# One float32 matmul in place of three split ones: expert layer 2 and the scan stage of a macaron block

## The chip, the cores and the metric

The kernel runs on the 8 cores of one Trainium2 chip, with the same program on every core. The metric is the device time in microseconds of the slowest core, taken as the median of several runs. The profile is one execution, read on its slowest core (core 2).

## What is computed

```python
x = x + 0.5 * ffn(layernorm(x))     # expert network
x = x + attn(layernorm(x))          # gated linear scan
x = x + 0.5 * ffn(layernorm(x))     # the same expert network again

def ffn(x):                         # all 4 experts run on every token, D = 256
    scores = x @ gate_W + gate_b;  two best experts, softmax over the two
    h = relu(layernorm(x @ W1[e] + b1[e], g1[e], be1[e]))
    y = layernorm(h @ W2[e] + b2[e], g2[e], be2[e])
    return x + sum of the two chosen y, weighted

def attn(x):                        # rms norm with gamma first, then
    q, k, v, g = x @ wq, x @ wk, x @ wv, x @ wg;  a = complex(x @ wa)
    a = sigmoid(|a|) * exp(i * phase(a))
    s[t] = a[t] * s[t-1] + k[t] * v[t]      # complex scan over 1024 tokens
    return (q * real(s) * silu(g)) @ wo
```

All arrays are float32; there are 4 sequences of 1024 tokens.

## The kernel before

Two cores share a sequence. Each core holds a whole sequence of 1024 tokens as four pairs of 128 tokens each ("blocks" 0 to 3 of 256 tokens): the first half of the sequence, or zeros, and the half that it owns (`FIRST_OWN` is 2). The first expert network runs on all four blocks (runs r = 0 to 3), the scan stage on blocks b = 0 to 3 with queries and outputs for blocks 2 and 3 alone, and the second expert network on the two own blocks (runs 4 and 5). Tokens lie on the partitions, except for transposed copies.

Every engine has its own list of calls, written out by hand at the end of the file (`@block.sync`, `gpsimd`, `tensor`, `scalar`, `vector`, lines 1068 to 1710). Each engine works its list strictly in that order; semaphores with counts hold it where it depends on another one. So the three stages overlap: the TensorE list, for instance, mixes layer 2 of runs 2 and 3 with the projections of block 0.

A step of an expert run goes so. VectorE normalises x (`norm_x`), TensorE transposes it (`x_transpose`), ScalarE takes the high part (`x_high`), VectorE the low part (`x_low`). TensorE forms the gate scores and layer 1 (`layer1`, four calls a run, each of 128 tokens and two experts, 512 columns wide). ScalarE sums squares (`squares_a`), and ScalarE and VectorE scale the result out of PSUM (`norm01`, `norm23`). TensorE transposes it (`h_transpose`), ScalarE applies relu with scale and bias (`relu`) and writes `hT32`. VectorE rounds that into `hT[0]` (`h_high`), VectorE or GpSimd writes the rest into `hT[1]` (`h_low`). TensorE does layer 2 (`layer2`, four calls a run of two experts and 128 tokens), ScalarE sums squares, VectorE multiplies by g2 (`scale_z`), and GpSimd or VectorE adds the weighted experts into x (`mix_on_pool`, `mix_on_vector`).

The scan stage transposes the normalised block (`z_transpose`), splits it into `zT` high and low (`z_high` on ScalarE, `z_low` on VectorE), and projects it with seven weights (`project_ar`, `ai`, `k`, `v`, `g`, `q`, and `out_product` with wo, whose operand is split by `y_high` and `y_low`). The rest is elementwise work and scans on VectorE, with help from ScalarE and GpSimd.

The matmul operands have the type `float32r` (F32R), which TensorE takes in reduced precision. To keep precision each operand is held as a high part, rounded to that type, and a low part, the remainder; `exact_product` (line 243) issues three matmuls for one product: high times high, high times low, low times high. The weights are split at the start: W1 and W2 are first centred (the mean over the outputs is taken off) by `weights_high` and `weights_low`, and the seven scan weights are copied and split by `scan_weights_high` on ScalarE and `scan_weights_low` on GpSimd out of buffers in which they were loaded. Transposes are plain float32 matmuls with an identity. `keep_busy` (line 263) issues eight matmuls of zeros where TensorE would stand idle.

Of the kernel before, what the change touches and what calls it, by code (L numbers as in the profile page):

```python
# [31 lines left out]
P = 128  # L32
D = 256
KT = D // P
E = 4
# [32 lines left out]
def macaron_kernel(nc, x_in, carry, gamma, wq, wk, wv, wa, wg, wo, gate_W, gate_b,  # L68
# [4 lines left out]
    with ExitStack() as ctx:  # L73
# [17 lines left out]
        w2 = sbr("w2", [P, KT, E * D])  # L91
# [6 lines left out]
        wp = {n: sbr(f"w_{n}", [P, KT, D]) for n in names}  # L98
# [17 lines left out]
        shared = [sb(f"shared{i}", [P, 2 * E * D]) for i in range(5)]  # L116
# [31 lines left out]
        hT32 = shared[4][:].rearrange("p (e t) -> p e t", e=E)  # L148
        hT = sbr("hT", [P, E, KT * PT])


        be2_raw = shared[4][0:3 * E, 0:D]
        w_raw = [shared[i][:].rearrange("p (k f) -> p k f", k=KT) for i in range(2)]
# [20 lines left out]
        wp_raw = dict(zip(names, (b[1].rearrange("p (k f) -> p k f", k=KT)  # L174
                                  for b in (sqa, sqb, mag, phi, flip, kvb, kvc))))
# [5 lines left out]
        w_high = [sem(f"w{layer + 1}_high") for layer in range(2)]  # L181
# [4 lines left out]
        aw_loaded, aw_ready, aw_high = sem("aw_loaded"), sem("aw_ready"), sem("aw_high")  # L186
# [7 lines left out]
            "wtr", "wev", "rmm", "radd", "l1", "sq", "rstd", "norm01", "norm23", "tr", "relu", "hhi", "l2", "zsq", "zstd", "zfree", "alpha")}  # L194
        A = {n: sem(f"at_{n}") for n in (
            "ln", "lnact", "z", "ztr", "zev", "zlo", "p_ar", "p_ai", "p_k", "p_v", "p_g", "p_q", "ar_sq", "ai_sq",
            "flip", "im", "k", "kv", "gate", "qsg", "lnm", "mag", "lnd", "rec", "angle", "decay",
            "turn", "frac", "turned", "sin", "fabs", "cos", "scan", "state", "yhi", "wo", "xadd")}

        low_done = [[sem(f"ffn_low_{r}_{eh}") for eh in range(2)] for r in range(RUNS)]  # L200
        mix = [[sem(f"ffn_mix_{r}_{j}") for j in range(2)] for r in range(RUNS)]
        gated_done, y_done = ([sem(f"at_{n}{b}") for b in range(BLOCKS - FIRST_OWN)] for n in ("gated_", "y_"))
# [97 lines left out]
        def gate_scores(pe, r):  # L300
# [7 lines left out]
            if r == BLOCKS:  # L308
                pe.wait_ge(A["zlo"], BLOCKS)
# [174 lines left out]
        def h_high(dve, r, e):  # L484

            dve.wait_ge(S["relu"], r * 8 + 2 * e + 2)
            dve.tensor_copy(hT[0][:, e, :], hT32[:, e, :]).then_inc(S["hhi"], 1)  # L487
# [1256 lines left out]
```

## Time and profile before

| | us |
|---|---|
| median of 3 runs | 230.0 |
| lowest and highest | 228.91, 230.27 |
| span of the profiled execution, slowest core | 229.3 |
| spans of all eight cores | 223.3 to 229.3 |
| busy: VectorE, TensorE, ScalarE, GpSimd | 191.9, 183.0, 152.0, 91.5 |

The profiled execution's own time is its span from the first to the last instruction of the slowest core, 229.3 us; the runs are timed around the whole execution. PE is TensorE, PEld its weight loads, DVE VectorE, ACT ScalarE, POOL GpSimd. The busy time of a matmul contains its latency, so successive matmuls overlap, and only the distance of their starts tells how fast they stream. A wait names the engine and line that ended it. In a row of a stretch the busy times stand in the order PE, PEld, DVE, ACT, POOL, and the clock behind them is the mean granted one as a share of 2.4 GHz.

### The profile page before, as it was taken

To read this page: it belongs to the slowest core of one execution; us is meant where nothing else is said; L and a number is where in the kernel's file an instruction comes from. 1 tells how busy PE (TensorE), PEld (TensorE's weight loads), DVE (VectorE), ACT (ScalarE), POOL (GpSimd) and SP (SyncE) were. 2 spreads that over 40 slices of the span, in tenths; PEclk is the share of its full clock that TensorE was granted. 3 is DMA by queue.
4 is the path that set the end of the run, shared out by engine and by line. 5 is a ranking of instruction groups with operands and counts; after the bars stand their busy time and mean duration, and the time that the engine had idled before them with its cause. 6 is when DMAs were issued, how large, how long until landed. Compare 5 with 4: busy or idle time off the path is not lost.

```text
span 229.3 us, 3541 instructions; the slowest of 8 cores (223.3 to 229.3 us)
## 1 busy us (share of the span) xinstructions
PE 183.0 (80%) x1113; PEld 145.3 (63%) x1113; DVE 191.9 (84%) x424; ACT 152.0 (66%) x459; POOL 91.5 (40%) x104
## 2 busy tenths in 40 slices
PE   5269679899899899898999564691296999999790
PEld 3256357577767577786888454691285867668580
DVE  3288749798998999999999988999999776856985
ACT  3362568876986798697967759467560246788742
POOL 6600000136587518169849640452405310000991
PEclk9958775999999999999999999798578899999978
DMA  5589400000000000000000000000000000000002
GB/s 149 132 222 324 144 1 3 0 0 0 3 0 3 3 0 0 1 3 0 1 3 0 1 3 0 0 0 0 0 3 0 0 1 0 4 0 0 3 23 69
DMA packets 6650, 6.30 MB, mean 27 GB/s; under 512 B 1066, under 2 KB 6504, under 8 KB 6632
## 3 DMA queue, kind: packets, MB, share of 16 engines
q1 hardware_dynamic: 6520, 6.06, 9.2%
q8 instruction: 9, 0.15, 0.3%
q14 instruction: 9, 0.07, 0.1%
q10 hardware_dynamic: 16, 0.01, 0.0%
q0 software_dynamic: 96, 0.01, 0.0%
HBM read 5.54 MB, written 0.52 MB: 26 GB/s over the span
## 4 chain that ended last, share of the span: by engine, by line
DVE 34%; PE 20%; issue 4%; ACT 3%; DVEq 1%; ACTq 0%
PE bank L246 6%; DVE x L541 5%; PE bank L247 4%; PE bank L248 4%; DVE kvb L803 4%; DVE phi L781 3%; DVE kvc L803 3%; DVE shared L508 2%; PE bank L373 2%; DVE sqa L776 2%; DVE phi L788 2%; DVE hT_hi L487 2%; DVE hT_lo L491 1%; DVE sqa L786 1%; ACT junk L573 1%
## 5 line engine op out<-in xcount | busy, mean ns | idle before, releaser
L573 ACT ACTIVATE junk<-bank 128x256 bf16<-128x256 f32 x96 | 35.9, 383 | 21.1 <-PE bank L338 13.0
L246 PE MATMUL bank<-w_hi,hT_hi 128*128 128x256 f32 x96 | 30.0, 313 | 0.0
L247 PE MATMUL bank<-w_lo,hT_hi 128*128 128x256 f32 x96 | 27.3, 285 | 0.0
L248 PE MATMUL bank<-w_hi,hT_lo 128*128 128x256 f32 x96 | 27.3, 285 | 0.0
L246 PE MATMUL bank<-w_hi,xT_hi 128*128 128x512 f32 x48 | 22.8, 475 | 3.5 <-ACT shared L590 3.5
L266 PE MATMUL bank<-zeros 128*128 128x256 bf16 x160 | 22.9, 307 | 2.4 <-POOL zeros L1120 2.4
L602 ACT ACTIVATE shared<-bank,cols 128x256 f32<-128x256 f32 x48 | 23.8, 566 | 1.2 <-PE bank L373 1.1
L246 PEld LDWEIGHTS bank<-w_hi,hT_hi 128*128 128x128 f32 x96 | 18.5, 193 | 6.1 <-issue 6.1
L626 POOL TENSOR_TENSOR shared<-shared,alpha 128x256 f32<-128x256 f32 x7 | 5.6, 801 | 40.0 <-DVE alpha L531 36.2
L266 PEld LDWEIGHTS bank<-zeros 128*128 128x128 bf16 x160 | 17.0, 110 | 6.1 <-POOL zeros L1120 2.4
L247 PE MATMUL bank<-w_lo,xT_hi 128*128 128x512 f32 x48 | 20.0, 417 | 0.0
L248 PE MATMUL bank<-w_hi,xT_lo 128*128 128x512 f32 x48 | 19.9, 415 | 0.0
L573 ACT ACTIVATION_READ_ACCUMULATOR junk<-bank 128x1 f32 x96 | 19.7, 205 | 0.0
L247 PEld LDWEIGHTS bank<-w_lo,hT_hi 128*128 128x128 f32 x96 | 18.6, 194 | 0.0
L248 PEld LDWEIGHTS bank<-w_hi,hT_lo 128*128 128x128 f32 x96 | 18.6, 194 | 0.0
L508 DVE TENSOR_TENSOR shared<-bank,g2b 128x512 f32<-128x512 f32 x24 | 16.1, 683 | 2.5 <-ACT junk L573 2.4
L541 DVE SCALAR_TENSOR_TENSOR x<-shared,alpha,x 128x256 f32<-128x256 f32 x20 | 14.9, 745 | 1.1
L1064 POOL TENSOR_TENSOR w_ar_lo<-sqa,w_ar_hi 128x512 fp32r<-128x512 f32 x1 | 1.6, 1603 | 35.4 <-ACT w_ar_hi L1060 35.4
L481 DVE TENSOR_SCALAR shared<-bank,r_a 128x256 f32<-128x256 f32 x24 | 10.5, 478 | 5.7 <-ACT r_a L550 5.6
L246 PEld LDWEIGHTS bank<-w_hi,xT_hi 128*128 128x128 f32 x48 | 9.8, 204 | 8.5 <-issue 5.3
L373 PE MATMUL bank<-ident,shared 128*128 128x128 f32 x96 | 14.4, 289 | 0.0
L487 DVE CAST hT_hi<-shared 128x512 fp32r<-128x512 f32 x24 | 12.3, 524 | 1.8 <-ACT shared L602 1.7
(223 smaller groups left out, 571.0 us busy)
## 6 DMA issues: line engine op xcount, KB each, us to landing
shared<-in_L_ffn_W SPq DMA_DIRECT2D x8, 256.0 KB, 4.9
x<-in_x SPq DMA_DIRECT2D x4, 256.0 KB, 7.0
g2b<-in_L_ffn_g SPq DMA_DIRECT2D x1, 512.0 KB, 7.0
out_x<-x SPq DMA_DIRECT2D x4, 128.0 KB, 1.7
sqa<-in_L_attn_wa SPq DMA_DIRECT2D x1, 256.0 KB, 6.2
sqb<-in_L_attn_wa SPq DMA_DIRECT2D x1, 256.0 KB, 6.5
mag<-in_L_attn_wk SPq DMA_DIRECT2D x1, 256.0 KB, 6.7
phi<-in_L_attn_wv SPq DMA_DIRECT2D x1, 256.0 KB, 6.5
```

Source lines behind the costliest of these rows:

```text
L246: pe.matmul(out, lh, rh, start=first, stop=False, skip_group_check=True)
L247: pe.matmul(out, lh, rl, start=False, stop=False, skip_group_check=True)
L248: return pe.matmul(out, ll, rh, start=False, stop=last, skip_group_check=True)
L266: pe.matmul(bank[:, 0:PT], zeros[:, 0:P], zeros[:], start=True, stop=True, skip_group_check=True)
L373: m = pe.transpose(bank[:, h * PT + j * P:h * PT + (j + 1) * P], hn[r % 2][:, j, e * D + h * P:e * D + (h + 1) * P], ident[:])
L481: dve.tensor_scalar(hn[r % 2][:, j, e * D:(e + 1) * D], L1B[1][:, (e - 2) * D:(e - 1) * D], r_a[:, e:e + 1], None, ALU.mult).then_inc(S["n ...
L487: dve.tensor_copy(hT[0][:, e, :], hT32[:, e, :]).then_inc(S["hhi"], 1)
L508: dve.tensor_tensor(u[r % 2][:, j, at], ZB[n % 2][:], g2b[:, at], ALU.mult).then_inc(S["zfree"], 1)
L541: m = dve.scalar_tensor_tensor(xs, u[r % 2][:, j, e * D:(e + 1) * D], alpha[r % 2][:, j, e:e + 1], xs, ALU.mult, ALU.add)
L573: act.activation(junk[:, to + e, :], bank[:, e * D:(e + 1) * D], ACT.Square, accum_out=sums[:, e:e + 1]).then_inc(signal, 1)
L602: act.activation(hT32[:, e, h * PT:(h + 1) * PT], TB[e % 2][:, h * PT:(h + 1) * PT], ACT.Relu, scale=cols[:, n:n + 1], bias=cols[:, 8 + n: ...
L803: dve.tensor_tensor_scan(v[s][:, at], mag[s][:, at], v[s][:, at], start, ALU.mult, ALU.add)\
```

## The change

Layer 2 of the experts and all products of the scan stage use plain float32 operands and one matmul each instead of three. The operands of the gate scores, of layer 1 and of the be2 product stay split.

- `h_high`, `h_low`, `z_low`, `y_high`, `y_low`, `scan_weights_high` and `scan_weights_low` go, with their calls and semaphores. `z_high` is now `z_evict` and writes float32. `out_product` reads the gated result itself.
- ScalarE's relu writes float32 into `hT`, of which there are now two buffers, one for even and one for odd runs; it waits for layer 2 of the run two before, and no longer for be2 to be split.
- W2 is loaded into `w2` and centred there in place by `weights_high`; `weights_low` is left for W1 alone. The scan weights are loaded into `wp[n]` directly. be2 is loaded into a tile of its own.

```diff
-        w2 = sbr("w2", [P, KT, E * D])
+        w2 = sb("w2", [P, KT, E * D])
-        wp = {n: sbr(f"w_{n}", [P, KT, D]) for n in names}
+        wp = {n: sb(f"w_{n}", [P, KT, D]) for n in names}
...
-        hT = sbr("hT", [P, E, KT * PT])
+        hT = [sb(f"hT{i}", [P, E, KT * PT]) for i in range(2)]
-        zT = [sbr(f"zT{i}", [P, KT, PT]) for i in range(2)]
-        yT = sbr("yT", [P, KT, PT])
+        zT = [sb(f"zT{i}", [P, KT, PT]) for i in range(2)]
...
         def layer2(pe, r, n):
             if j == 0:
-                pe.wait_ge(low_done[r][eh], 2)
+                pe.wait_ge(S["relu"], r * 8 + 4 * (eh + 1))
...
-                    m = exact_product(pe, bank[:, (e % 2) * D:(e % 2 + 1) * D], part(hT, slice(None), e, tok),
-                                      part(w2, slice(None), h, slice(e * D, (e + 1) * D)), False,
-                                      e % 2 == 1 and h == KT - 1)
+                    m = pe.matmul(bank[:, (e % 2) * D:(e % 2 + 1) * D], hT[r % 2][:, e, tok],
+                                  w2[:, h, e * D:(e + 1) * D], start=False,
+                                  stop=e % 2 == 1 and h == KT - 1, skip_group_check=True)
...
         def norm01(act, r, j):
-            if r < 2 and j == 0:
+            if r == 0 and j == 0:
                 for eh in range(2):
-                    act.wait_ge(w_ready[r][eh], 2 * KT)
+                    act.wait_ge(w_ready[0][eh], 2 * KT)
...
         def relu(act, r, e):
             if r == 0 and e == 0:
                 act.wait_ge(cols_ok, 1)
-                act.wait_ge(be2_ready, 4)
             act.wait_ge(S["tr"], r * 4 + e + 1)
-            if r > 0:
-                act.wait_ge(low_done[r - 1][e // 2], 2)
+            if r > 1:
+                act.wait_ge(S["l2"], (r - 2) * 4 + 2 * (e // 2 + 1))
...
         def project(pe, n, b):
             for h in range(KT):
                 for k in range(KT):
-                    m = exact_product(pe, scan_bank(n, b)[:, h * PT:(h + 1) * PT],
-                                      part(wp[n], slice(None), k, slice(h * P, (h + 1) * P)),
-                                      part(zT[b % 2], slice(None), k), h == 0 and k == 0, h == KT - 1 and k == KT - 1)
+                    m = pe.matmul(scan_bank(n, b)[:, h * PT:(h + 1) * PT], wp[n][:, k, h * P:(h + 1) * P],
+                                  zT[b % 2][:, k], start=h == 0 and k == 0, stop=h == KT - 1 and k == KT - 1,
+                                  skip_group_check=True)
...
         def project_ar(pe, b):
             if b == 0:
-                pe.wait_ge(aw_ready, len(names))
-            pe.wait_ge(A["zlo"], b + 1)
+                pe.wait_ge(aw_loaded, 16 * len(names))
+            pe.wait_ge(A["zev"], KT * (b + 1))
...
         def out_product(pe, b):
-            pe.wait_ge(y_done[b - FIRST_OWN], 1)
+            pe.wait_ge(gated_done[b - FIRST_OWN], 1)
...
-                    m = exact_product(pe, scan_bank("o", b)[:, j * D:(j + 1) * D],
-                                      part(yT, slice(None), k, slice(j * P, (j + 1) * P)),
-                                      part(wp["o"], slice(None), k),
-                                      j == 0 and k == 0, j == 1 and k == KT - 1)
+                    m = pe.matmul(scan_bank("o", b)[:, j * D:(j + 1) * D],
+                                  kvc[b % 2][:, k * PT + j * P:k * PT + (j + 1) * P], wp["o"][:, k],
+                                  start=j == 0 and k == 0, stop=j == 1 and k == KT - 1, skip_group_check=True)
...
         def weights_high(act, layer, eh):
-                act.activation((w1, w2)[layer][0][at], w_raw[layer][at], ACT.Identity, bias=mean).then_inc(w_high[layer], 1)
+                if layer == 0:
+                    act.activation(w1[0][at], w1_raw[at], ACT.Identity, bias=mean).then_inc(w1_high, 1)
+                else:
+                    act.activation(w2[at], w2[at], ACT.Identity, bias=mean).then_inc(w_ready[1][eh], 1)
```

In the list of VectorE 24 calls of `h_high`, 17 of `h_low`, 4 of `z_low`, 2 of `y_high` and the 2 of `weights_low` for W2 are struck, in GpSimd's 7 of `h_low`, 7 of `scan_weights_low` and 2 of `y_low`, in ScalarE's 7 of `scan_weights_high`. Nothing else in the lists moves.

## Rows read from the trace of the kernel before

**Rows 1.** The page's busy line: busy us (share of the span) xinstructions.

```profile
PE 183.0 (80%) x1113; PEld 145.3 (63%) x1113; DVE 191.9 (84%) x424; ACT 152.0 (66%) x459; POOL 91.5 (40%) x104
```

**Rows 2.** Stretches: length, busy us of each engine (xinstructions), clock, DMA share, GB/s.

```profile
0.00:43.60 43.60, 30.81 (x132) 21.38 (x132) 27.98 (x92) 23.19 (x78) 7.21 (x23) 0.80 0.46 128
43.60:118.00 74.40, 71.13 (x458) 56.46 (x458) 70.00 (x151) 60.25 (x207) 42.89 (x44) 1.00 0.01 1
118.00:176.10 58.10, 35.91 (x269) 32.77 (x268) 55.27 (x87) 37.71 (x60) 25.67 (x22) 0.88 0.00 1
176.10:212.00 35.90, 34.85 (x199) 26.65 (x200) 25.16 (x71) 22.35 (x81) 4.00 (x3) 0.95 0.00 1
```

**Rows 3.** TensorE in order of time: start us, us, line, operation, tiles.

```profile
112.59 0.38 PE L246 MATMUL bank<-w_hi,hT_hi 128*128 128x256 f32 x1
...
114.10 0.28 PE L246 MATMUL bank<-zT_hi,w_k_hi 128*128 128x256 f32 x1
...
116.98 1.05 PE L266 MATMUL bank<-zeros 128*128 128x256 bf16 x8
```

**Rows 4.** TensorE's waits, 43.6 to 118 us: us in total, times, longest.

```profile
PE bank L390 <- DVE shared L508: 2.6, 3, 1.0
PE bank L246 <- ACT shared L590: 1.0, 1, 1.0
PE bank L246 <- DVE flip L758: 0.6, 1, 0.6
```

**Rows 5.** TensorE in order of time, layer 1.

```profile
195.28 0.40 PE L246 MATMUL bank<-w_hi,xT_hi 128*128 128x512 f32 x1
195.51 0.39 PE L247 MATMUL bank<-w_lo,xT_hi 128*128 128x512 f32 x1
```

**Rows 6.** TensorE in order of time, gate scores.

```profile
193.21 0.25 PE L314 MATMUL bank<-gw,xT_hi 128*128 128x8 f32 x1
193.32 0.25 PE L316 MATMUL bank<-gw,xT_lo 128*128 128x4 f32 x1
```

**Rows 7.** VectorE's instructions by line: busy us, mean ns, idle before.

```profile
L491 DVE TENSOR_TENSOR hT_lo<-shared,hT_hi 128x512 fp32r<-128x512 f32 x17 | 12.8, 762 | 0.2
L487 DVE CAST hT_hi<-shared 128x512 fp32r<-128x512 f32 x24 | 12.3, 524 | 1.8 <-ACT shared L602 1.7
...
L1008 DVE SCALAR_TENSOR_TENSOR w_lo<-shared,wmeans,w_hi 128x256 fp32r<-128x256 f32 x16 | 6.6, 480 | 0.1
...
L751 DVE SCALAR_TENSOR_TENSOR zT_lo<-bank,cols,zT_hi 128x256 fp32r<-128x256 f32 x8 | 3.5, 473 | 0.0
```

**Rows 8.** The same by line, from 43.6 to 118 us.

```profile
L487 DVE CAST hT_hi<-shared 128x512 fp32r<-128x512 f32 x15 | 8.5, 582 | 0.2 <-ACT shared L602 0.2
L491 DVE TENSOR_TENSOR hT_lo<-shared,hT_hi 128x512 fp32r<-128x512 f32 x9 | 7.1, 801 | 0.0
```

**Rows 9.** VectorE in order of time, the copies of imaginary parts.

```profile
118.30 0.68 DVE L764 COPY sil<-bank 128x512 f32<-128x512 f32 x1
...
138.70 0.69 DVE L764 COPY sil<-bank 128x512 f32<-128x512 f32 x1 [0.58 <-PE bank L248]
```

**Rows 10.** TensorE's waits, 118 us to the end.

```profile
PE bank L653 <- DVE z L744: 3.0, 2, 2.6
PE bank L246 <- DVE zT_lo L751: 2.5, 2, 2.1
...
PE bank L390 <- DVE shared L508: 0.9, 1, 0.9
...
PE bank L246 <- ACT shared L590: 0.5, 1, 0.5
PE bank L390 <- DVE hT_lo L491: 0.4, 1, 0.4
```

**Rows 11.** TensorE in order of time, block 3's q projection and gate behind it.

```profile
176.90 0.56 PE L246 MATMUL bank<-zT_hi,w_q_hi 128*128 128x256 f32 x1
...
179.57 0.17 PE L314 MATMUL bank<-gw,xT_hi 128*128 128x8 f32 x1
```

More of the change, by code:

```diff
@@ L113, in macaron_kernel @@
         wmeans = sb("wmeans", [P, 2, 2, KT * 2])
-        shared = [sb(f"shared{i}", [P, 2 * E * D]) for i in range(5)]
+        shared = [sb(f"shared{i}", [P, 2 * E * D]) for i in range(4)]
+        be2_raw = sb("be2_raw", [3 * E, D])[:]
         st_x = sb("st_x", [P, 2, 6])
@@ L147, in macaron_kernel @@
         u = [shared[2 + i][:].rearrange("p (j f) -> p j f", j=2) for i in range(2)]
-        hT32 = shared[4][:].rearrange("p (e t) -> p e t", e=E)
-        hT = sbr("hT", [P, E, KT * PT])
-        be2_raw = shared[4][0:3 * E, 0:D]
-        w_raw = [shared[i][:].rearrange("p (k f) -> p k f", k=KT) for i in range(2)]
+        hT = [sb(f"hT{i}", [P, E, KT * PT]) for i in range(2)]
+        w1_raw = shared[0][:].rearrange("p (k f) -> p k f", k=KT)
         st_t = sb("st_t", [P, 2, 6])
@@ L180, in macaron_kernel @@
                              for what in ("loaded", "ready"))
-        w_high = [sem(f"w{layer + 1}_high") for layer in range(2)]
+        w1_high = sem("w1_high")
         prep = [[sem(f"w{layer + 1}_means{eh}") for eh in range(2)] for layer in range(2)]
@@ L745, in norm_t @@
                                   ALU.subtract, ALU.mult).then_inc(A["z"], 1)
-        def z_low(dve, b):
-            dve.wait_ge(A["zev"], KT * (b + 1))
-            hi, lo = zT[b % 2]
-            for k in range(KT):
-                m = dve.scalar_tensor_tensor(lo[:, k], scan_bank("z", b)[:, k * PT:(k + 1) * PT], cols[:, 16 + k:17 + k],
-                                             hi[:, k].bitcast(F32), ALU.mult, ALU.subtract)
-            m.then_inc(A["zlo"], 1)
         def left(dve, b):
@@ L975, in weight_means @@
             c = Chain(dve, prep[layer][eh], KT + 1, 0)
-            raw, wmean = experts(w_raw[layer], eh), wmeans[:, layer, eh, :]
+            raw, wmean = experts((w1_raw, w2)[layer], eh), wmeans[:, layer, eh, :]
             dve.wait_ge(w_loaded[layer][eh], 16 * 2)
@@ L1001, in weights_high, with weights_low @@
             for at, mean in weight_rows(layer, eh):
-                act.activation((w1, w2)[layer][0][at], w_raw[layer][at], ACT.Identity, bias=mean).then_inc(w_high[layer], 1)
-        def weights_low(dve, layer, eh):
-            hi, lo = (w1, w2)[layer]
-            dve.wait_ge(w_high[layer], 2 * KT * (eh + 1))
-            for at, mean in weight_rows(layer, eh):
-                dve.scalar_tensor_tensor(lo[at], w_raw[layer][at], mean, hi[at].bitcast(F32), ALU.add, ALU.subtract)\
-                   .then_inc(w_ready[layer][eh], 1)
+                if layer == 0:
+                    act.activation(w1[0][at], w1_raw[at], ACT.Identity, bias=mean).then_inc(w1_high, 1)
+                else:
+                    act.activation(w2[at], w2[at], ACT.Identity, bias=mean).then_inc(w_ready[1][eh], 1)
+        def weights_low(dve, eh):
+            hi, lo = w1
+            dve.wait_ge(w1_high, 2 * KT * (eh + 1))
+            for at, mean in weight_rows(0, eh):
+                dve.scalar_tensor_tensor(lo[at], w1_raw[at], mean, hi[at].bitcast(F32), ALU.add, ALU.subtract)\
+                   .then_inc(w_ready[0][eh], 1)
         def rows_transpose(pe):
@@ L1075, in load_w @@
                 for e in (2 * eh, 2 * eh + 1):
[L1076 removed]
+                    sp.dma_start((w1_raw, w2)[layer][:, :, e * D:(e + 1) * D],
                                  (W1, W2)[layer][e].rearrange("(k p) f -> p k f", p=P)).then_inc(w_loaded[layer][eh], 16)
```

137 lines of the change are left out of this document (19 added, 118 removed).

## The prediction

> **What bounds the kernel now.** I read the page's busy line first, then the busy time by stretch, TensorE's waits, its instructions in order of time, and VectorE's. The busy line [rows 1] has VectorE at 84% and TensorE at 80%: neither is the bound by that alone. The table by stretch [rows 2] parts the span. Up to 43.6 us TensorE has 30.8 us of work at a mean clock of 0.80, waiting for loads, statistics and first evictions. From 43.6 to 118 us (most of the first expert network, and seven projections between) TensorE is busy 71.1 of 74.4 us, VectorE 70.0, ScalarE 60.3. From 118 to 176 us (the scans) it is VectorE, 55.3 of 58.1; from 176 to 212 us (the second expert network) TensorE again, 34.9 of 35.9. The rest is a chain through all of them.
>
> A matmul's busy time holds latency too, so I go by starts. Behind its bias matmul a layer 2 call issues twelve matmuls: from 112.59 to 114.10, 1.51 us, of which about 0.11 is the start. The two projections behind it issue 24 in 2.88 us, 0.12 apart, and nothing stands between [rows 3]. From 43.6 to 118 us TensorE waits 4.2 us in all: 2.6 for VectorE's scaling of layer 2 (L508), 1.0 for ScalarE, 0.6 for VectorE's flip [rows 4]. So of two nearly full engines TensorE is the tighter: what VectorE sheds returns at most 3.2 us here, and what TensorE gets beyond that shows.
>
> **What one unsplit product costs.** No row has a plain float32 matmul other than transposes. From below: one pass, 0.12 us [rows 3]. From above: the kernel forms three of the four cross products of high and low parts; one instruction that multiplies whole numbers must cover the fourth too. Four passes of 256 columns are what two matmuls of 512 columns stream, and these start 0.23 us apart [rows 5]: 0.47 us, an estimate. Upper end: 0.11 more for a load that nothing covers (the gate's matmuls of 4 and 8 columns start 0.11 apart [rows 6]), 0.58. Three passes now take 0.35 in layer 2 and 0.36 in a projection. I take **0.47**, near the upper end, because the kernel's own split says that a reduced pass loses the low part. A layer 2 call grows by 4 x 0.12 = 0.47 us, a projection by 0.44; ends -0.94 and +0.91.
>
> The Trainium skill prices it as well: FP8 and Floating Point Precision, TensorE Precision Notes, has true float32 as four passes of the array, by which the sum below would stand; no row here shows it.
>
> **What is removed.** On VectorE [rows 7]: 24 high copies of h, 12.3 us; 17 low parts of h, 12.8; 8 low parts of z, 3.5; half of the 16 low parts of weights, 3.3; two copies of y of the kind of L487, 1.0. That is 32.9 us. On GpSimd 7 low parts each of h and of the scan weights and 2 of y, on ScalarE seven copies of scan weights: no matmul from 43.6 us on waited for GpSimd but the out products, and ScalarE has slack under TensorE [rows 2]; I give both 0. Nothing is added but a second buffer of h and a tile of its own for be2. The DMAs keep number, size and order and only change target; the scan weights' consumer, the first projection, comes some 60 us behind their issue, 0. ScalarE's first relu loses its wait for be2, which had been there for microseconds, 0. SyncE's and GpSimd's queues keep their order.
>
> **The sum**, against this execution's own 229.3 us:
> 1. To 43.6 us: 0. VectorE loses 3.3 us of weight work, covered by TensorE's layer 1 at the low clock; the wait at 43.6 is for ScalarE's norm behind layer 1. Ends -0.5 and 0.
> 2. 43.6 to 118: 16 layer 2 calls and 7 projections, 16 x 0.47 + 7 x 0.44 = +10.6 on TensorE. The waits for VectorE go, -3.2: it sheds 8.5 + 7.1 here [rows 8]. Net +7.4, and block 1's imaginary projection ends at 124.4 instead of 117.0 [rows 3].
> 3. Next late: VectorE's copy of that projection, at 118.30 [rows 9], 1.3 us behind the product. It comes at 124.5, +6.2, and VectorE, which had run without a break, now waits ahead of it.
> 4. 118 to 138.5: VectorE sheds two low parts of z, 1.8. But from block 1's imaginary part to block 3's TensorE takes 21.5 us, of which 5.5 are waits (the first two of [rows 10]) and 16.0 work in eight projections; with 8 x 0.44 that is 19.5, so block 3's ends at 143.9. VectorE's copy of it, at 138.70 after a wait of 0.58 for it [rows 9], starts at 144.0. In all **+5.3**.
> 5. 138.5 to 176: VectorE without a break but for one copy of y, -0.5. In all **+4.8**.
> 6. Block 3's q projection stands ahead of gate and layer 1 and runs at 1.2 GHz: 12 matmuls in 2.67 us [rows 11]; 16 passes for 12 are +0.9.
> 7. 186 to 212: four layer 2 calls of run 4 in a queue without gaps, 4 x 0.47 = +1.9. The last out product's +0.47 falls into TensorE's wait of 0.5 for ScalarE [rows 10], 0.
> 8. The end: run 5's layer 2 waits 0.4 us for a low part and 0.9 for a scaling that stands behind four more splits [rows 10]; I give back 0.9. Its second call is longer by 0.5 on the path; the two behind it are covered by VectorE's mixing.
> Sum: 4.8 + 0.9 + 1.9 - 0.9 + 0.5 = +7.2, so 236.5. The median of the runs, 230.0, lies 0.7 above this execution: **237 us**. At 0.43 a product step 2 is +3.7 and the end about 233; at 0.58 it is +18 and the end near 250.
>
> **Rivals.**
> A. *Two passes or fewer; faster.* The product takes 0.23, one 512-column matmul [rows 5]. It is decided on TensorE between 43.6 and 118: the sign turns where 92 products x (T - 0.35) make 3.2, at T = 0.385. At 0.23 TensorE sheds 11 us and its waits, but ScalarE with 60.3 of 74.4 [rows 2] lets no more than some 8 show; the scans give 2.3, the second network 3: 217 us. For it: the price is unseen. Against: the fourth cross product. With a single pass the other two engines bound and it is little less. Chance 0.15.
>
> The Trainium skill has a sentence for this rival: Perfetto Trace Analysis, Engine Utilization, halves the output rate for a mode of low and high float32 parts, which would be two passes and the 217; no row here shows it.
>
> B. *Relief and load cancel; no change.* The product is 0.40 to 0.43, or the start gaps of TensorE's calls (0.11 each in rows 3) shrink with fewer instructions. 229 to 233. For: VectorE is nearly as full as TensorE. Against: the waits are 4.2 us and not more. Chance 0.15.
> C. *Loads in the open*, 0.58 a product, 250 us. Against: each load hides under the matmul before it today [rows 3]. Chance 0.06.
> D. *Shorter latency wins though the product costs 0.47.* Layer 2 may start 1.2 us sooner behind its relu; if TensorE's order could use it in each of six runs that is 7 us, 229. Against: between 43.6 and 118 no wait is for a low part [rows 4]. Chance 0.04.
> The forecast keeps 0.60.
>
> **How the numbers follow.** A measurement here tells about 1%, 2.3 us, from no change. Faster: A and a part of D, 0.18. Same: most of B and D, 0.13. Slower: the forecast, C and the rest of B, 0.69. The forecast's own range is 233 to 242 (0.43 to 0.50 a product). To leave out no more than 2 in 10 it reaches over B and D down to 227, and up to 243; A and C stay out.
>
> **What would show it.** Right: products that start 0.45 to 0.48 apart; VectorE busy near 160 us and waiting for TensorE between 60 and 125; block 1's imaginary copy at 124 to 126, block 3's at 143 to 145; TensorE's waits in its first full stage near 1 us. Wrong: products closer than 0.385 (A), that stage grown by under 2 us with products of 0.47 (B, D), or gaps of 0.1 at each load (C).

## The result and the profile after

The changed kernel takes **231.6 us** (median of 20 runs) against 230.2 us for the kernel before (20 runs, the same chip): ratio 1.0053, 95% interval 1.0038 to 1.0067. Forecast were 237 us. By the ratio it is slower by 1.2 us and not by 7. The interval leaves out 1, but this is less than the 1% that the prediction counted as telling from no change. The time lies below the forecast's own 233 to 242 us, inside its wider 227 to 243, and in the range of rival B. Times are medians of all executions; those that the chip disturbed are left out of this ratio and of all below, and the profiled execution of e5 is such a one.

The page's busy line of the changed kernel and two of its groups:

```profile
span 228.5 us, 3083 instructions; the slowest of 8 cores (222.8 to 228.5 us)
...
PE 195.1 (85%) x929; PEld 144.7 (63%) x929; DVE 151.7 (66%) x365; ACT 149.0 (65%) x452; POOL 66.0 (29%) x88
...
L390 PE MATMUL bank<-w,hT 128*128 128x256 f32 x192 | 47.9, 392 | 0.0
...
L643 PE MATMUL bank<-zT,w_k 128*128 128x256 f32 x32 | 9.3, 443 | 4.7 <-ACT kvb L840 4.7
```

Against [rows 1] TensorE is 12.1 us busier, VectorE 40.2 us less busy, GpSimd 25.5. The line of layer 2 shows something else: the program has 96 products there, the trace 192 matmuls. One matmul on float32 operands is recorded as two.

The same stretches as [rows 2], for the changed kernel's slowest core, in the same columns:

```profile
0.00:43.60 43.60, 32.54 (x134) 22.53 (x135) 25.01 (x87) 23.85 (x80) 7.21 (x23) 0.80 0.46 128
43.60:118.00 74.40, 74.40 (x350) 54.62 (x350) 45.91 (x118) 56.28 (x197) 21.47 (x30) 1.00 0.00 1
118.00:176.10 58.10, 42.77 (x240) 35.56 (x239) 53.24 (x84) 38.70 (x64) 26.33 (x22) 0.91 0.00 1
176.10:212.00 35.90, 35.14 (x167) 25.11 (x166) 16.99 (x60) 21.75 (x80) 1.23 (x1) 0.96 0.00 1
```

From 43.6 to 118 us TensorE is now busy without a break and VectorE for 45.9 us instead of 70.0: the mechanism of step 2. TensorE's order of time at the place of [rows 3] gives the price (start, us, line, operation, tiles, number merged):

```profile
113.76 0.39 PE L385 MATMUL bank<-bias,ones 3*128 3x512 bf16 x1
114.08 1.99 PE L390 MATMUL bank<-w,hT 128*128 128x256 f32 x8
115.91 1.89 PE L643 MATMUL bank<-zT,w_k 128*128 128x256 f32 x8
117.63 1.89 PE L643 MATMUL bank<-zT,w_ai 128*128 128x256 f32 x8
119.36 1.04 PE L261 MATMUL bank<-zeros 128*128 128x256 bf16 x8
```

A projection of four products goes from 115.91 to 117.63 and the next to 119.36: 1.73 us, **0.43 us a product** and not 0.47. A call of layer 2 takes 1.83 us from its first product to the next call, against 1.51 before. The Trainium skill (FP8 and Floating Point Precision, TensorE Precision Notes) has true float32 as four passes of the array; this trace is nearer to that than to three or two, as 0.43 us is 3.7 times the 0.117 us of a rounded matmul.

VectorE in order of time, its copies of the imaginary parts, that stand against [rows 9]:

```profile
119.56 0.69 DVE L739 COPY sil<-bank 128x512 f32<-128x512 f32 x1 [0.76 <-PE bank L643]
...
138.42 0.69 DVE L739 COPY sil<-bank 128x512 f32<-128x512 f32 x1 [1.00 <-PE bank L643]
```

Both now wait for TensorE, as steps 3 and 4 say, but the first comes 1.3 us later than before and the second 0.3 sooner, where 6.2 and 5.3 later were forecast. TensorE's waits from 118 us to the end, against [rows 10]:

```profile
PE bank L707 <- POOL kvc L923: 5.7, 1, 5.7
PE bank L643 <- ACT kvb L840: 4.7, 1, 4.7
PE bank L291 <- DVE xf L415: 3.8, 1, 3.8
PE bank L643 <- DVE flip L733: 0.8, 1, 0.8
...
PE bank L637 <- DVE z L727: 0.3, 1, 0.3
```

The waits ahead of block 2's and block 3's projections, 2.6 and 2.1 us before, are 0.3 and 0.8: TensorE's lateness went into them. The waits of the last run of the expert network are gone.

The next table has the median of the eight cores in each kernel's profiled execution: the starts of three calls on TensorE. "Scan" is the filler behind block 1's imaginary projection (it ends step 2), "run 4" that run's transposes (end of step 5), "layer 2" its layer 2 (end of step 6). The first column is the length of the stage itself, from the first product of run 0's layer 2 (near 45 us) to "scan", taken core by core.

The starts scatter: cores of one execution reach "scan" up to 4.5 us apart (e5), and the control e13 has "scan" at 114.4 against 115.2 at the same time of its runs. The length of the stage does not: in each kernel but e4 its eight cores lie within 0.25 us, and e13 has the length of the kernel before. So what a change is worth in this stage is read from the first column.

| kernel | stage | scan | run 4 | layer 2 | ratio of the runs |
|---|---|---|---|---|---|
| before | 69.34 | 115.2 | 174.3 | 197.5 | 1 |
| changed | 72.47 | 118.5 | 173.8 | 198.1 | 1.0053 |
| e1, no splits, four passes | 76.08 | 120.9 | 177.2 | 201.7 | 1.0235 |
| e2, no splits, three passes | 65.25 | 110.5 | 168.1 | 193.7 | 0.9839 |
| e3, splits, four passes | 77.08 | 122.9 | 181.6 | 204.3 | 1.0348 |
| e4, no splits, one pass | 56.30 | 101.2 | 161.6 | 188.9 | 0.9491 |
| e5, scan stage alone | 68.16 | 113.5 | 170.5 | 193.0 | 1.0005 |
| e6, layer 2 alone | 70.66 | 115.6 | 173.4 | 196.5 | 1.0001 |
| e13, control | 69.31 | 114.4 | 173.6 | 196.3 | 1.000 |
| e14, GpSimd's low parts narrow | 66.58 | 112.7 | 171.8 | 194.3 | 0.9837 |
| e15, VectorE's low parts narrow | 67.18 | 113.5 | 172.7 | 195.2 | 0.9897 |
| e16, both narrow | 65.32 | 111.5 | 170.6 | 193.8 | 0.9842 |

### The profile page after: what moved, and what is told of

It is laid out like the page before. It is cut to its first block and busy times, and to the rows that moved or that the text cites. A ratio compares the mean times of both kernels' runs of the same rounds, so it can differ in the third digit from the quotient of the medians.

```text
span 228.5 us, 3083 instructions; the slowest of 8 cores (222.8 to 228.5 us)
## 1 busy us (share of the span) xinstructions
PE 195.1 (85%) x929; PEld 144.7 (63%) x929; DVE 151.7 (66%) x365; ACT 149.0 (65%) x452; POOL 66.0 (29%) x88
## 5 line engine op out<-in xcount | busy, mean ns | idle before, releaser
L390 PE MATMUL bank<-w,hT 128*128 128x256 f32 x192 | 47.9, 392 | 0.0
L390 PEld LDWEIGHTS bank<-w,hT 128*128 128x128 f32 x192 | 34.5, 189 | 9.6 <-issue 5.8
L610 POOL TENSOR_TENSOR shared<-shared,alpha 128x256 f32<-128x256 f32 x7 | 4.5, 647 | 110.1 <-DVE alpha L516 104.0
L586 ACT ACTIVATE hT<-bank,cols 128x256 f32<-128x256 f32 x48 | 23.7, 567 | 2.3 <-PE bank L368 2.2
L643 PE MATMUL bank<-zT,w_k 128*128 128x256 f32 x32 | 9.3, 443 | 4.7 <-ACT kvb L840 4.7
L368 PEld LDWEIGHTS bank<-ident,shared 128*128 128x128 f32 x96 | 11.5, 147 | 1.8 <-issue 1.1
L309 PE MATMUL bank<-gw,xT_hi 128*128 128x8 f32 x24 | 6.6, 291 | 5.5 <-DVE xT_lo L422 4.6
L243 PEld LDWEIGHTS bank<-w_hi,xT_lo 128*128 128x128 f32 x48 | 9.7, 202 | 2.4
L643 PEld LDWEIGHTS bank<-zT,w_k 128*128 128x128 f32 x32 | 7.0, 225 | 6.2 <-ACT kvb L840 5.1
L242 PEld LDWEIGHTS bank<-w_lo,xT_hi 128*128 128x128 f32 x48 | 9.9, 207 | 1.2
```

Source lines behind the costliest of these rows:

```text
L242: pe.matmul(out, lh, rl, start=False, stop=False, skip_group_check=True)
L243: return pe.matmul(out, ll, rh, start=False, stop=last, skip_group_check=True)
L368: m = pe.transpose(bank[:, h * PT + j * P:h * PT + (j + 1) * P], hn[r % 2][:, j, e * D + h * P:e * D + (h + 1) * P], ident[:])
L390: m = pe.matmul(bank[:, (e % 2) * D:(e % 2 + 1) * D], hT[r % 2][:, e, tok], w2[:, h, e * D:(e + 1) * D], start=False, stop=e % 2 == 1 and ...
L586: act.activation(hT[r % 2][:, e, h * PT:(h + 1) * PT], TB[e % 2][:, h * PT:(h + 1) * PT], ACT.Relu, scale=cols[:, n:n + 1], bias=cols[:, 8 ...
L643: m = pe.matmul(scan_bank(n, b)[:, h * PT:(h + 1) * PT], wp[n][:, k, h * P:(h + 1) * P], zT[b % 2][:, k], start=h == 0 and k == 0, stop=h ...
```

## Experiments: load and relief apart

The change puts a load on TensorE and takes one from the other engines. e1, e2 and e4 are the changed kernel with each plain product replaced by four, three or one matmuls on rounded operands (the low parts are left out of the result, and ScalarE keeps the copies that round the scan weights); e3 is the kernel before with a fourth matmul, low by low, in each product of layer 2 and the scan stage.

```diff
+        def passes(pe, out, lhs, rhs, first, last):        # e1: 4, e2: 3, e4: 1
+            for i in range(4):
+                m = pe.matmul(out, lhs, rhs, start=first and i == 0, stop=last and i == 3, ...)
```
```diff
+            pe.matmul(out, ll, rh, start=False, stop=False, ...)          # e3
+            return pe.matmul(out, ll, rl, start=False, stop=last, ...)
```

> The changed kernel with each unsplit product made of four float32r matmuls on the rounded operands alone (0.47 us a product, the price of the forecast, where the float32 product measured 0.43); the low parts are left out and ScalarE's seven copies of the scan weights stay. Theory P (the forecast's chain holds and only the price was off): block 1's imaginary projection ends 7 us later than before, TensorE's first full stage grows by 7 to 8 us where it grew by 3.3 with the float32 product, and the time is 235 to 237.5 us, ratio 1.022 to 1.032. Rival R (TensorE's load is soaked up by VectorE's relief whatever it is): ratio under 1.012.

Measured: 235.65 us, ratio 1.0235 (1.0205 to 1.0265). TensorE in order of time, where the changed kernel's rows stand above:

```profile
117.56 2.08 PE L251 MATMUL bank<-zT,w_k 128*128 128x256 f32 x16
119.48 2.08 PE L251 MATMUL bank<-zT,w_ai 128*128 128x256 f32 x16
121.40 1.05 PE L270 MATMUL bank<-zeros 128*128 128x256 bf16 x8
```

Four passes in matmuls of their own take 1.92 us a projection, 0.48 a product, about the forecast's price. With it the end lies 1.3 us under the forecast's 237: the sum is nearly right at its own price. The stage grows by 6.7 us (76.08 against 69.34), where step 2 has 7.4.

> The same with three float32r matmuls a product: VectorE's and GpSimd's relief alone, at TensorE's old load (low parts left out, ScalarE's copies of scan weights stay). Theory P: the first full stage of TensorE loses the 3.2 us of waits for VectorE, the scans two low parts and a copy of y (2.3) less what TensorE's projections hold back, the end about 1: 224 to 226 us, ratio 0.970 to 0.985. Rival R: VectorE's relief is worth more than its waits showed, 220 us or less, ratio under 0.96.

Measured: 226.12 us, ratio 0.9839 (0.9820 to 0.9858). This is the change's relief without its load. The stage is **4.1 us** shorter than before (65.25 against 69.34), where step 2 gives 3.2 back. "Run 4" comes 6.2 us sooner, yet layer 2 behind it only 3.8: between 166 and 192 us the cores of this execution have a clock of 0.80 to 0.93.

> The kernel before with a fourth matmul, low times low, in each product of layer 2 and the scan stage: the load alone, without relief, 0.47 us a product. Theory P: TensorE gets 92 x 0.117 = 10.8 us in its first full stage less the waits for VectorE that vanish as TensorE falls behind (3.2), then 1.9 in the second network and 0.9 at the q projection; VectorE's scan work is all there, so TensorE's lateness is soaked up by less: 238 to 241 us, ratio 1.035 to 1.05. Rival R: TensorE had room; under 234 us, ratio under 1.017.

Measured: 238.13 us, ratio 1.0348 (1.0333 to 1.0363). This is the load without the relief: the stage is 7.7 us longer for 92 more matmuls of 0.117 us (10.8 us). The other 3 us went into TensorE's waits for VectorE, 3.2 us in [rows 4], most of which are gone.

> The same relief with one float32r matmul a product: TensorE's load of layer 2 and the projections cut to a third (low parts left out). It shows which engine bounds once TensorE does not. Theory P: ScalarE (56 of 74 us busy in that stage) and the latency of the steps; the first full stage loses 10 to 14 us and the time is 211 to 217 us, ratio 0.92 to 0.945. Rival R: VectorE's scans and latencies set the time already, 220 us or more, ratio over 0.955.

Measured: 218.63 us, ratio 0.9491 (0.9474 to 0.9509), between the two expectations. The same stretch of time on the slowest core, which now reaches into the scans (columns as in [rows 2]):

```profile
43.60:118.00 74.40, 62.75 (x295) 43.78 (x294) 56.39 (x127) 64.53 (x216) 31.18 (x39) 0.82 0.00 1
```

TensorE's largest waits over the whole span (us, times, longest):

```profile
PE bank L251 <- ACT kvb L847: 9.3, 2, 8.2
PE bank L645 <- DVE z L734: 8.0, 2, 5.3
PE bank L251 <- POOL yR L930: 5.8, 1, 5.8
```

ScalarE is now the busiest engine of the stretch (64.5 of 74.4 us), TensorE waits for all three others, and its granted clock is 0.82 where the changed kernel has 1.00. The stage is 9 us shorter than with three passes (56.30 against 65.25, cores between 55.2 and 58.6), for 184 matmuls of 0.117 (21.5 us) less. So TensorE's load no longer sets it alone; whether ScalarE, the waits or the low clock holds it is not told apart here. Rival A's cap was too low, as this stage gave back 13.0 us where ScalarE's 60.3 us [rows 2] were to leave some 8; and A's 217 us for two passes was too fast, as one pass takes 218.6.

## Experiment: the price by itself

e8 adds 80 matmuls at the end of TensorE's stream, sixteen of each form with nothing between them: rounded operands of 256 and of 512 columns, then unsplit float32 of 256, 512 and 128 columns. They read weights and write a bank that nobody reads.

```diff
+            for lhs, rhs in forms:
+                for _ in range(16):
+                    pe.matmul(AB[:, 0:rhs.shape[-1]], lhs, rhs, start=True, stop=True, ...)
```

> The kernel before with 80 matmuls more at TensorE's end, all cores, 16 each: float32r of 256 and of 512 columns, plain float32 of 256, of 512 and of 128 columns. It measures the price by itself. Theory P: float32r starts 0.117 and 0.233 apart, plain float32 of 256 columns 0.43, of 512 0.86, of 128 0.22 a product: four times the columns at 2.4 GHz with next to nothing on top (0.427), where a float32r matmul carries 9% on its columns. Rival S (the 0.43 is four passes at 0.117 with the first loads hidden): float32 of 512 columns at 0.93.

The groups of that line on core 1 (columns as in [rows 7]):

```profile
L292 PE MATMUL bank<-w_hi,w_lo 128*128 128x512 f32 x48 | 17.7, 525 | 0.0
L292 PE MATMUL bank<-w_hi,w_lo 128*128 128x256 f32 x48 | 9.1, 347 | 0.0
L292 PE MATMUL bank<-w_hi,w_lo 128*128 128x128 f32 x32 | 3.7, 275 | 0.0
```

Its stretches inside the three unsplit forms (columns as in [rows 2]):

```profile
228.00:234.00 6.00, 6.00 (x30) 5.28 (x28) 0.00 (x0) 0.00 (x0) 0.00 (x0) 1.00 0.00 0
235.00:247.00 12.00, 12.00 (x30) 5.30 (x29) 0.00 (x0) 0.00 (x0) 0.00 (x0) 1.00 0.00 1
249.00:251.50 2.50, 2.50 (x24) 2.50 (x24) 0.00 (x0) 0.00 (x0) 0.00 (x0) 1.00 0.00 0
```

Each 48 is 16 rounded matmuls and 32 records of sixteen unsplit ones; the 32 of 128 columns are sixteen again: two records each. A stretch counts every record that reaches into it, so one or two more than start in it: some 28 in 6.0 us, 28 in 12.0 and 22 in 2.5. The recorded starts lie 0.216 us apart for 256 columns, 0.429 for 512 and 0.112 for 128, so a product takes **0.43, 0.86 and 0.22 us**. The rounded ones start 0.120 and 0.227 apart. An unsplit product thus costs 3.6 rounded matmuls of 256 columns at these gaps, and not four. The rival with 0.93 for 512 columns falls.

## Experiments: the change in parts

e5 has the scan stage unsplit and layer 2 as before; e6 the reverse. e7 has the scan stage unsplit and, of layer 2, only run 5's, from a second unsplit copy of W2 that ScalarE centres while it is idle.

```diff
-                    m = exact_product(pe, scan_bank(n, b)[...], part(wp[n], ...), part(zT[b % 2], ...), ...)   # e5
+                    m = pe.matmul(scan_bank(n, b)[...], wp[n][...], zT[b % 2][:, k], ...)
```
```diff
-                    m = exact_product(pe, bank[...], part(hT, slice(None), e, tok), part(w2, ...), ...)        # e6
+                    m = pe.matmul(bank[...], hT[r % 2][:, e, tok], w2[:, h, e * D:(e + 1) * D], ...)
```
```diff
+                    if r == LAST:                                                       # e7, beside e5's lines
+                        m = pe.matmul(out, hT32[:, e, tok], w2p[:, h, e * D:(e + 1) * D], ...)
```

> The kernel before with the scan stage's products alone unsplit (and its operands' splitting gone); layer 2 keeps its three matmuls and its splits. Theory P: seven projections at 0.26 us more each, +1.8 on TensorE in its first full stage, against about 1 of waits that two low parts of z and GpSimd's and ScalarE's weight copies give back; then the scans, bound by VectorE, lose 1.5 to 2.3: 228 to 230 us, ratio 0.990 to 1.000. Rival L (the scan part is what costs, since its products stand on the path into the second network): 231 us or more, ratio over 1.004.

Measured: 230.23 us, ratio 1.0005 (0.9980 to 1.0030), a miss at the edge. Yet the median core begins run 4 at 170.5 us, 3.8 sooner than before. The stage gives 1.2 of that (68.16 against 69.34), the scans behind it 2.1. What became of it is in the section on the clock, below.

> The kernel before with layer 2 alone unsplit; the scan stage keeps its splits. Theory P: 16 calls at 0.31 more, +5.0, less most of the 4.7 us that relief was worth there, then +1.3 for four calls in the second network less 0.9 at the end; the scans take up 1 of TensorE's lateness: 230 to 232.5 us, ratio 1.000 to 1.010. Rival L: layer 2 is the part that gains, by 15.6 us less on VectorE: 228.5 or less, ratio under 0.993.

Measured: 230.03 us, ratio 1.0001 (0.9979 to 1.0022), at the expectation's low end.

In the stage the two parts do not add up: e5 is 1.2 us shorter than before and e6 1.3 longer, the whole change 3.1 longer. The load does, by the rows above: seven projections at 0.29 are 2.0 us, sixteen calls at 0.32 are 5.1. The relief does not: 3.2 us in e5, 3.8 in e6 and 4.0 with both, as each part by itself takes away nearly all of TensorE's waits (e5 keeps one of 0.5 us, e6 none).

> The scan stage unsplit, and of layer 2 run 5 alone (the last), where VectorE's splits stand on the path; runs 0 to 4 keep three matmuls. W2 has a plain copy of its own that ScalarE centres while it waits for the second network. Theory P: float32 belongs where VectorE or latency bounds, the split where TensorE does, so this is 0.3 to 1 us faster than the scan stage alone: 227 to 229.5 us, ratio 0.986 to 0.997. Rival L: no better than the scan stage alone or slower, ratio above that kernel's by 0.002.

Measured: ratio 0.9926 (0.9882 to 0.9970), from four executions of 226.0 to 229.2 us; all twelve have a median of 229.32. That is in the expected range, and faster than both kernels.

## Experiments: the clock behind the scan stage

The metric takes the slowest of eight cores, and in e5 their spans go with their clock. Of the 72 core spans of the nine executions behind its ratio, 17 have a mean granted clock of 0.930 to 0.955 and a median of 222.3 us, 32 one of 0.86 to 0.90 and 227.6 us; most others lie between. In the changed kernel's profiled execution core 4 takes 228.5 us and core 6 takes 222.8; their stretch from 172 to 184 us:

```profile
core 4: us, PE busy (x) PEld busy (x) DVE busy (x) ACT busy (x) POOL busy (x), PEclk, DMA share, GB/s
172.00:184.00 12.00, 9.42 (x38) 7.15 (x39) 8.56 (x25) 2.45 (x10) 4.22 (x3) 0.86 0.00 0
...
core 6: us, PE busy (x) PEld busy (x) DVE busy (x) ACT busy (x) POOL busy (x), PEclk, DMA share, GB/s
172.00:184.00 12.00, 11.77 (x54) 7.81 (x52) 8.42 (x31) 4.84 (x21) 1.26 (x1) 1.00 0.00 0
```

On seven of eight cores TensorE falls to its low level (1.2 of 2.4 GHz) for some microseconds behind the waits of 5.7 and 3.8 us shown above, among run 4's first products. From run 4's transposes to its layer 2 they take 23.9 to 25.5 us, core 6 takes 22.5. e9 to e12 fill the three longest waits of the scan stage with ten more groups of the kernel's own filler (eight matmuls on zeros, 0.87 us a group), in the changed kernel, the kernel before, e5 and e7:

```diff
+            warm_scan(pe, 20)      # four groups ahead of the last K projection
             project_k(pe, 3)
...
             warm_scan(pe, 7)
+            warm_scan(pe, 30)      # four more ahead of the first out product
...
             warm_scan(pe, 13)
+            warm_scan(pe, 40)      # two more ahead of run 4's transposes
```

> The changed kernel with ten more groups of eight matmuls on zeros (0.87 us a group at full clock) in TensorE's three idle stretches of the scan stage: four ahead of the last block's K projection (a wait of 4.7 us now), four more ahead of the first out product (5.7), two more ahead of the transposes of run 4 (3.8). Theory F (part of the times is TensorE's clock): in the changed kernel seven of eight cores show the low level again between 170 and 182 us, in the middle of run 4's first products, and take 23.7 to 25.5 us from those transposes to layer 2; the one core without it takes 22.5. With the idle stretches filled the low level leaves those 12 us, the stretch takes 22.5 on nearly all cores, and the slowest core gains 1.5 to 3: ratio 0.985 to 0.995. Rival G (the clock falls whether TensorE idles there or not, or the added matmuls make TensorE late): the low level stays, ratio 1.00 to 1.02.

Measured: 230.32 us in a single execution, so there is no ratio. Theory F is not borne out: the low level left the stretches from 144 to 148 and 156 to 160 us, but between 172 and 184 us six cores still show 0.86 and one 0.61. As without the added fillers, one core of eight is free of it.

> The kernel before with the same ten groups of matmuls on zeros (its waits there are 5.1, 9.3 and 2.3 us). Theory F: five of its eight cores show the low level between 172 and 182 us and they are the slow ones (227 to 229.3 us against 223.3 to 226); filled, they join the others: ratio 0.980 to 0.992. Rival G: 0.998 to 1.015.

Measured: 229.25 us, ratio 0.9949 (0.9929 to 0.9968). Core 0 of the kernel before in that stretch, then core 0 of the filled one:

```profile
172.00:184.00 12.00, 9.80 (x53) 7.90 (x51) 10.09 (x26) 2.65 (x11) 5.51 (x4) 0.86 0.00 0
```

```profile
172.00:184.00 12.00, 11.32 (x69) 8.43 (x67) 10.58 (x29) 4.07 (x15) 4.93 (x4) 1.00 0.00 1
```

Five cores of the kernel before show 0.86 there, three 1.00; the first take some 23.5 us from the transposes to layer 2, the others 22.5. Filled, all eight show 1.00 and take 22.2 to 22.5. The mechanism is shown here. Its worth is half a per cent, between the two expectations and near the 1.0 us that those five cores gain in this stretch. Between 212 and 228 us both kernels have a clock of 0.79 to 0.88, so nothing is gained there.

> Only the scan stage unsplit, with the same ten groups of matmuls on zeros. Unfilled, its cores fall in two groups, 221 to 223 us at a mean clock near 0.94 and 226 to 229 near 0.88, and the slowest core makes the time of the kernel before though the scan stage ends 3.8 us sooner on the median core. Theory F: filled, the slow group empties and the 3.8 us show: ratio 0.965 to 0.980. Rival G: 0.995 to 1.010.

Measured: ratio 0.9927 (0.9871 to 0.9984), from three executions of 226.7 to 230.0 us; all ten have a median of 230.31. That is outside both ranges. In the profiled execution one core takes 228.0 us, the others 222.2 to 224.9.

> The scan stage and layer 2 of run 5 unsplit, with the same ten groups of matmuls on zeros. Unfilled it stands at 0.9926, its cores between 220 and 228 us. Theory F: slowest core near 222 to 223, ratio 0.965 to 0.980, the fastest kernel of the study that computes the whole product. Rival G: 0.990 to 1.005.

Measured: ratio 0.9954 (0.9906 to 1.0002), from seven executions of 227.3 to 230.4 us, against 0.9926 unfilled: nothing gained, the rival's range. Again one core stays behind (227.1 us, the others 222.6 to 223.9).

## Experiments: whose relief it is

Step 2's relief was 4.1 us and not 3.2. The four waits of TensorE that it takes away, in the kernel before:

```profile
58.13 0.37 PE L390 MATMUL bank<-bias,ones 3*128 3x512 bf16 x1 [0.67 <-DVE shared L508]
80.13 0.38 PE L390 MATMUL bank<-bias,ones 3*128 3x512 bf16 x1 [1.02 <-DVE shared L508]
...
93.57 0.39 PE L246 MATMUL bank<-zT_hi,w_ai_hi 128*128 128x256 f32 x1 [0.62 <-DVE flip L758]
...
108.64 0.37 PE L390 MATMUL bank<-bias,ones 3*128 3x512 bf16 x1 [0.91 <-DVE shared L508]
```

All four are waits for VectorE. What made VectorE late? The kernel before has a clue in the gate's small comparisons. VectorE in order of time (start, us), then GpSimd in the same stretch:

```profile
71.05 0.39 DVE L443 TENSOR_TENSOR cmp_gt<-sc 128x32 f32<-128x32 f32 x1
71.36 1.30 DVE L444 TENSOR_TENSOR cmp_eq<-sc 128x32 f32<-128x32 f32 x1
...
72.78 0.19 DVE L446 TENSOR_TENSOR cmp_eq<-cmp_eq,lower 128x32 f32<-128x32 f32 x1
```

```profile
70.09 1.30 POOL L1064 TENSOR_TENSOR w_g_lo<-flip,w_g_hi 128x512 fp32r<-128x512 f32 x1
71.33 1.28 POOL L491 TENSOR_TENSOR hT_lo<-shared,hT_hi 128x512 fp32r<-128x512 f32 x1
```

The comparison that starts with GpSimd's low part lasts as long as it, 1.30 us for work of 0.19. e13 to e16 are the kernel before with all three matmuls of a product in layer 2 and the scan stage reading the high parts (the low parts are left out of the result), and the low parts formed on 8 columns in place of 512: none of them, GpSimd's 14, VectorE's 25, or both.

```diff
+            t = slice(0, 8 if narrow else KT * PT)
+            eng.tensor_tensor(hT[1][:, e, t], hT32[:, e, t], hT[0][:, e, t].bitcast(F32), ALU.subtract)
```

> Control: the kernel before, but the three matmuls of a product in layer 2 and in the scan stage all read the high parts; the low parts are still formed in full and are not used (they are left out of the result). Both theories: as the kernel before, ratio 0.997 to 1.003, and the fillers behind block 1's imaginary projection start at 115 to 115.5 us on the median core.

Measured: 230.13 us, ratio 1.0000 (0.9986 to 1.0014); the fillers at 114.4 us, 0.6 under the expectation. The stage has its old length, 69.31 us, and the four waits are there.

> As e13, but GpSimd's 14 low parts of 128x512 (of h and of the scan weights) are formed on 8 columns each; VectorE's instructions keep their number and size. Theory C (GpSimd's long subtractions hold VectorE up, and the gate's small comparisons most): the mean of the comparisons falls from 558 to below 250 ns, VectorE loses 5 us of busy time or more, and the fillers start 1 to 2 us sooner than in e13: ratio 0.992 to 0.998. Rival L (that time of VectorE was cover, the forecast's 0 for GpSimd stands): the comparisons get shorter, the fillers start within 0.4 us of e13, ratio 0.998 to 1.002.

Measured: 226.24 us, ratio **0.9837** (0.9807 to 0.9867), more than either expectation. The fillers start 1.8 us sooner than in the control, as expected, and the stage is **2.7 us** shorter (66.58 against 69.31). Of TensorE's four waits one is left:

```profile
104.88 0.37 PE L390 MATMUL bank<-bias,ones 3*128 3x512 bf16 x1 [0.91 <-DVE shared L509]
```

The comparisons on VectorE in this kernel:

```profile
L454 DVE SCALAR_TENSOR_TENSOR sexp<-rank,sexp 128x8 f32<-128x8 f32 x6 | 1.9, 310 | 0.2
L451 DVE TENSOR_TENSOR cmp_gt<-cmp_gt,cmp_eq 128x32 f32<-128x32 f32 x6 | 1.1, 184 | 0.0
L444 DVE TENSOR_TENSOR cmp_eq<-sc 128x32 f32<-128x32 f32 x6 | 1.1, 182 | 0.0
L443 DVE TENSOR_TENSOR cmp_gt<-sc 128x32 f32<-128x32 f32 x6 | 1.1, 181 | 0.0
```

The four small groups come from 10.8 us in the control (12.0 in the kernel before) to 5.2, and VectorE, with the same instructions, is busy 183.7 us against 191.6. VectorE waited for GpSimd nowhere in this stage, in neither kernel, so it was held up while it worked. Part of the ratio may be the clock: between 166 and 192 us this execution has 0.93 to 1.00, the control 0.86 to 1.00. The Trainium skill (GPSIMD Engine Reference, Specifications) says that GpSimd shares its SBUF interfaces with VectorE and contends with VectorE's instructions of two SBUF inputs; this trace agrees: the comparisons have two such inputs, and one takes 1.30 us beside GpSimd, 0.18 without.

> As e13, but VectorE's 17 low parts of h and 8 of z are formed on 8 columns each (the 24 high copies stay); GpSimd's stay full. Theory C: the fillers start 2 to 3.2 us sooner than in e13. Rival L: 3.5 or more, all of the relief that was measured.

Measured: 227.78 us, ratio 0.9897 (0.9864 to 0.9930); fillers 0.9 us sooner than the control, less than either expectation. But the cores of this execution reached the stage 1.2 us later (run 0's layer 2 at 46.3 against 45.1 us); the stage itself is **2.1 us** shorter (67.18), in theory C's range. The first two waits, of 0.7 and 1.0 us, stay; the other two are gone.

> As e13, with GpSimd's and VectorE's low parts both on 8 columns. Theory C: the fillers start 4 to 5 us sooner than in e13, near the 110.5 us of the kernel with three passes and no splits; ratio 0.980 to 0.988. Rival L: as e15, within 0.4 us.

Measured: 226.69 us, ratio 0.9842 (0.9796 to 0.9888); fillers 3.0 us sooner, where 4 to 5 were expected, and the stage **4.0 us** shorter (65.32). All four waits are gone, and the length is e2's within 0.1 us: the 24 high copies (12 us of VectorE), which only e2 drops as well, add nothing once the low parts are gone. The two reliefs, 2.7 and 2.1, do not add up, as the wait at 93.57 goes with either. The first two waits go with GpSimd's low parts alone, the last with VectorE's alone.

## Why the forecast was wrong

By the landmarks of the table and the medians of the cores' spans (227.3 us before, 228.0 after):

| stretch | forecast | measured |
|---|---|---|
| step 2, to "scan" | +7.4 | +3.3 |
| steps 3 to 5, to "run 4" | -2.6 | -3.9 |
| step 6, to "layer 2" | +0.9 | +1.1 |
| steps 7 and 8, to the end | +1.5 | +0.1 |
| sum | +7.2 | +0.7 (+1.2 in the runs) |

**Step 2 is the one that failed, by two of its terms.** Its mechanism held: TensorE the bound, without a break, with the load added and the waits for VectorE gone. Of the 3.3 us, 0.2 lie ahead of the first layer 2 call, and the stage itself grew by 3.1.

The first term is the load, 10.6 us in the forecast. The price of a product was 0.47 and is 0.43 us, so sixteen calls at 0.32 and seven projections at 0.29 make 7.1, which is 3.5 less. The choice had been the start gap of *rounded* matmuls of 512 columns [rows 5], taken twice, 0.47; two records of the unsplit form stand 0.43 apart (e8). e1, which pays 0.48, has a stage 3.6 us longer than the changed kernel.

The second term is the relief, 3.2 in the forecast and 4.1 us in e2, 0.9 more. With both, 7.4 less 3.5 and 0.9 is 3.0, against 3.1 measured. The forecast gave back TensorE's four waits at their recorded length, but taking a wait away returned more: in e14 three of them, 2.3 us in the rows of the kernel before, returned 2.7. About 0.15 each, by estimate, is that two matmuls without a wait between them overlap in their busy times (0.28 us long, 0.12 apart), the overlap that the prediction itself names. The rest of the 0.9 stays open.

Whose waits they were the forecast had wrong as well, though this cost its sum nothing in step 2. It put all four down to what VectorE sheds and gave GpSimd's low parts 0, on the ground that no matmul waited for them. They held VectorE up: its busy time fell by 40.2 us and not by the 32.9 of its own instructions. With GpSimd's low parts still in place two of the waits stay and the relief is 2.1 us (e15); with them alone narrowed it is 2.7 (e14).

**Steps 3 and 4** held in kind: VectorE waits for TensorE's imaginary parts, and TensorE's waits ahead of the projections of blocks 2 and 3 shrink. At 0.43 the eight projections between the two imaginary parts take 8 x (1.73 - 1.44) = 2.3 us more than their 16.0, so 18.3 us against 21.5: up to 3.2 us are made good there, and not 2.0. The rest of the 3.9 is **step 5**, forecast at 0.5. The forecast's "at 0.43 the end about 233" was 1.4 too high, with 0.9 of it the relief of step 2.

**Step 6** came as a number (+1.1), but not in the q projection:

```profile
175.08 3.28 PE L643 MATMUL bank<-zT,w_q 128*128 128x256 f32 x8
177.80 0.57 PE L309 MATMUL bank<-gw,xT_hi 128*128 128x8 f32 x1
```

TensorE in order of time on core 4: it takes 2.72 us against 2.67 [rows 11], since part of it runs at full clock now; the low level lies later and reaches the first of the gate's matmuls. Cores with a clock of 1.00 there take 22.5 us from run 4's transposes to layer 2 in both kernels. So what the stretch grew by is the low level, on seven cores in place of five and for longer on two of them, and the match with the forecast is luck. It also makes the sign: at run 4 the changed kernel is 0.5 us ahead of the one before, and it falls behind here. That it is slower was forecast from the load, which by then had been made good. Whether the change itself brings the low level on is not shown.

**Steps 7 and 8** were +1.9 and -0.4. At 0.43 the four calls cost 4 x 0.32 = 1.3 and step 8 gives back 0.6, +0.7; measured was +0.1. The other 0.6 is within what two executions differ by, and stays open.

**Rival B** had this price and this range, 229 to 233 us, at a chance of 0.15. Its other form, smaller start gaps of TensorE's calls, did not come: behind its bias matmul layer 2 still starts after 0.3 us. Rival A's two passes and rival C's loads in the open fall with e8: 0.43 is not 0.23, and there is no gap of 0.1 us at a load. Rival D's shorter latency shows in no length: e2, which forms no low parts and no high copies, and e16, which keeps all these instructions, have the same stage within 0.1 us.

**The clock** moves times by as much as the whole difference of the two kernels (e10: 1.2 us), through where its low stretches fall; no step of the forecast had it but for step 6.

## What to carry to other kernels

An unsplit float32 matmul costs 3.6 rounded ones here and a split of three costs three plus its splits. e7, with the unsplit one in the scan stage and in layer 2 of the last run and the split elsewhere, was faster than either kernel. So weigh the two stage by stage, and measure a form's price by itself when the sum hangs on it. Do not give an engine's work 0 because nobody waits for it: compare the shortest and the longest instruction of one shape on its neighbour. Measure a stage from its own start, core by core: the starts here scatter by up to 4.5 us, the length by 0.2. Reliefs that take away the same waits do not add up. And where the slowest core sets the time, read the clock of all cores before a gain is called lost.

## What the runs showed of the hardware

- A matmul on unsplit float32 operands is two records of the trace, 0.216 us apart at 256 columns and full clock, 0.429 at 512, 0.112 at 128; its time is nearly proportional to its columns, that of a rounded one is not quite (0.120 and 0.227).
- A VectorE instruction of 32 columns with two SBUF inputs took 1.30 us beside a GpSimd subtraction of 1.28 us, and 0.18 otherwise. Fourteen such subtractions on GpSimd, for which no matmul waited, held a stage of 69.3 us up by 2.7.
- Removing waits of 0.67, 1.02 and 0.62 us of TensorE (2.3 in all) shortened that stage by 2.7 us.
- Fillers in TensorE's waits cleared the low clock level from 172 to 184 us on all eight cores in the kernel before; in the changed one seven of eight cores showed it with them as without.
